# Ternary feed-forward layer: layer norm and layer in one block, rounding in groups of four batches, straight-line groups, second weights quantised on GpSimd

**Profile.** How to read it: one execution, slowest core, us unless ns; L and a number is a source line. 1 busy time by engine, 2 the same in 40 slices (tenths; PEclk the granted TensorE clock), 3 DMA queues, 4 the chain that set the end, 5 groups by cost and what they waited for, 6 DMA issues and landing times. The chain is left out here.

```text
span 2614.1 us, 57565 instructions
## 1 busy us (share of the span) xinstructions
PE 2394.8 (92%) x19853; PEld 1823.5 (70%) x19853; DVE 2092.8 (80%) x4399; ACT 1724.4 (66%) x4448; POOL 695.6 (27%) x895
## 2 busy tenths in 40 slices
PE   5976799999999946999999999698999999999798
PEld 3663477777777624677777777496777777776798
DVE  4457888888888778888888888578888888887766
ACT  2420377777777723677777777424777777776797
POOL 2000233333333101333333332254333333331000
PEclk9988899999999967999999999798999999999899
DMA  5620323323332201323323332103233233321100
GB/s 148 211 86 5 68 72 92 81 64 87 81 84 55 58 9 37 79 71 92 81 64 86 81 85 66 41 0 74 67 93 81 69 82 82 87 51 35 75 1 14
DMA packets 69849, 182.64 MB, mean 70 GB/s; under 512 B 14232, under 2 KB 41228, under 8 KB 69100
## 3 DMA queue, kind: packets, MB, share of 16 engines
q1 hardware_dynamic: 69584, 179.23, 27.7%
HBM read 71.34 MB, written 0.82 MB: 28 GB/s over the span
## 5 line engine op out<-in xcount | busy, mean ns | idle before, releaser
L937 DVE TENSOR_REDUCE attn_mx<-attn_pmax 100x1 f32<-100x484 f32 (+1 forms) x2304 | 1403.5, 653 | 238.6 <-PE attn_pmax L737 225.1
L1063 ACT ACTIVATE attn_pbuf<-attn_sc 128x400 f32<-128x400 f32 x2304 | 1048.6, 512 | 187.8 <-PE attn_sc L758 183.2
L737 PE MATMUL attn_pmax<-attn_T,attn_R 96*100 96x484 f32 (+1 forms) x2304 | 941.8, 411 | 2.3 <-ACT all_xnT L206 1.8
L758 PE MATMUL attn_sc<-attn_R,attn_T 100*128 100x400 f32 (+1 forms) x2304 | 818.4, 370 | 0.9 <-ACT attn_pbuf L1063 0.9
L737 PEld LDWEIGHTS attn_pmax<-attn_T,attn_R 96*100 96x100 f32 x2304 | 387.4, 169 | 169.7 <-DVE attn_mx L937 95.4
L758 PEld LDWEIGHTS attn_sc<-attn_R,attn_T 100*128 100x128 f32 (+1 forms) x2304 | 421.1, 184 | 89.1 <-ACT attn_pbuf L1063 28.5
L778 PE MATMUL attn_acc<-attn_pbuf,all_vaug 128*32 128x200 f32 x9312 | 477.3, 337 | 2.4 <-ACT attn_pbuf L1063 1.8
L778 PEld LDWEIGHTS attn_acc<-attn_pbuf,all_vaug 128*32 128x32 f32 x9312 | 261.9, 109 | 171.0 <-issue 98.0
L1139 POOL TENSOR_TENSOR attn_clo<-all_cT,attn_chi 128x362 fp32r<-128x362 f32 (+1 forms) x174 | 168.1, 966 | 369.5 <-ACT attn_chi L1025 369.2
L1133 POOL TENSOR_TENSOR attn_R<-attn_ms,all_mask 4x400 fp32r<-4x400 f32 x192 | 164.2, 855 | 271.9 <-ACT attn_ms L1052 268.5
L1125 POOL TENSOR_TENSOR attn_hl<-attn_qb,attn_hl 32x100 fp32r<-32x100 f32 x192 | 75.9, 395 | 588.4 <-ACT attn_hl L1046 588.2
(11 more groups left out here) (337 smaller groups left out, 3056.0 us busy)
## 6 DMA issues: line engine op xcount, KB each, us to landing
attn_T<-attn_khi SPq DMA_DIRECT2D x384, 180.5 KB, 3.8
all_cT<-in_ctxT SPq DMA_DIRECT2D x64, 722.0 KB, 4.2
attn_T<-attn_klo SPq DMA_DIRECT2D x192, 180.5 KB, 3.9
bidaf_cN<-in_ctx SPq DMA_DIRECT2D x16, 704.0 KB
ffn_w<-in_L_fc1T SPq DMA_DIRECT2D x1, 2048.0 KB, 7.8
ffn_w<-in_L_fc2T SPq DMA_DIRECT2D x1, 2048.0 KB, 12.1
ffn_bias<-in_L_bias SPq DMA_DIRECT2D x1, 1024.0 KB
all_X<-in_x SPq DMA_DIRECT2D x1, 800.0 KB
```

Source lines behind the costliest of these rows:

```text
L737: nc.tensor.matmul(pmax[0:S, k % MR, 0:MC[c]], R[0:KROWS, g, h, :], T[0:KROWS, par, g, at:at + MC[c]], start=True, stop=True).then_inc(max ...
L758: nc.tensor.matmul(sc[0:n, t % SR, 0:GQ], T[0:SROWS, par, g, t * P:t * P + n], R[0:SROWS, g, :, :].rearrange("p h s -> p (h s)"), start=Tr ...
L937: dve.tensor_reduce(mx[:, sp, h, c:c + 1], pmax[0:S, k % MR, 0:MC[c]], AX.X, ALU.max)\
L1063: act.activation(pbuf[:, place(g, t // 2), t % 2, :], sc[:, t % SR, 0:GQ], ACT.Exp)\
```

**Old kernel.**

| what | value |
|---|---|
| time, median of 3 | 2615.95 us |
| the profiled execution | 2615.96 us, span 2614.1 us |
| PE / DVE / ACT / POOL busy | 2394.8 / 2092.8 / 1724.4 / 695.6 us |
| DVE, last addition of the attention before, ends | 917.64 us |
| DVE, last addition of the ternary layer, ends | 1025.11 us |
| granted TensorE clock, 920 to 940 us | 0.50 |
| granted clock, 950:960, 960:970, 980:990, 1010:1020 | 1.00, 0.63, 0.68, 0.83 |
| 16 transposes of hidden values on PE, group 0 / group 1 | 1.96 / 3.65 us |
| 8 products that spread the factors on PE | 1.43 to 1.87 us |
| DVE, rounding of one weight matrix, 128x512, one step | 0.43 to 0.49 us |

**Task.**

```python
def act_quant(x):
    scale = 127.0 / jnp.clip(jnp.max(jnp.abs(x), axis=-1, keepdims=True), 1e-05)
    return jnp.clip(jnp.round(x * scale), -128, 127) / scale
def weight_quant(w):
    scale = 1.0 / jnp.clip(jnp.mean(jnp.abs(w)), 1e-05)
    return jnp.clip(jnp.round(w * scale), -1, 1) / scale
...
h = bit_linear(x, w1)                          # 128 -> 512
h = depthwise_conv1d(h.transpose(0, 2, 1), conv_w, conv_b)
h = h.transpose(0, 2, 1)
h = jax.nn.silu(h)
return bit_linear(h, w2)                       # 512 -> 128
...
x = x + _L1_ffn_ref(_layernorm(x, axis=-1), L1_ffn_w1, L1_ffn_conv_w, L1_ffn_conv_b, L1_ffn_w2)
```

**Patch.** The layer norm and the layer become one block. The 8-bit rounding of the layer norm goes by groups of four batches, and the first group's products and its convolution stand between the rounding of the second and the third group. The rounding of the second weights is moved from DVE to POOL, behind the layer norm's powers. The loop is written out, and `outer`, `factors`, the transposes and the products of groups past the last are left out.

```diff
-    def round_tokens(self, dve):
-        chain.after(dve.tensor_reduce(amax[:], XN[:], AX.X, ALU.max, apply_absolute_value=True))
-        ...
-        chain.after(dve.tensor_tensor(XN[:], XN[:], up[:].unsqueeze(2).to_broadcast([S, B, D]), ALU.mult))
-        chain.after(dve.tensor_scalar(XN[:], XN[:], ROUND, None, ALU.add))
-        ...
+    def round_group(self, dve, chain, i):
+        b = slice(4 * i, 4 * i + 4)
+        x, amax, inv, up, down = self.m.XN[:, b, :], self.amax[:, b], self.inv[:, b], self.up[:, b], self.down[:, b]
+        wide = [S, 4, D]
+        dve.wait_ge(self.xn_ready, 4 * i + 4)
+        chain.after(dve.tensor_reduce(amax, x, AX.X, ALU.max, apply_absolute_value=True))
+        chain.after(dve.tensor_scalar(amax, amax, 1e-5, None, ALU.max))
+        chain.after(dve.reciprocal(inv, amax))
+        chain.after(dve.tensor_scalar(up, inv, 127.0, None, ALU.mult))
+        chain.after(dve.tensor_tensor(x, x, up.unsqueeze(2).to_broadcast(wide), ALU.mult))
+        chain.after(dve.tensor_scalar(x, x, ROUND, None, ALU.add))
+        chain.after(dve.tensor_scalar(down, amax, 1.0 / 127.0, None, ALU.mult))
+        chain.after(dve.tensor_scalar(x, x, ROUND, 127.0, ALU.subtract, ALU.min))
+        dve.scalar_tensor_tensor(out=x, in0=x, scalar=-128.0, in1=down.unsqueeze(2).to_broadcast(wide),
+                                 op0=ALU.max, op1=ALU.mult).then_inc(self.rounded, 4)
...
-        layernorm_phase(nc, m, "ln3", quantize=True, prefetch=prefetch)
+        ln = LayerNorm(nc, m, Scope(nc, ctx, "ln3"), p_t, quantize=True)
...                                                     # TensorE
+            ln.tensor(pe, range(0, BG))
             pe.wait_ge(w_ready, 1)
-            for c in range(HC):
+            for c in range(2):
                 hidden(0, c)
+            ln.tensor(pe, range(BG, 2 * BG))
+            for c in range(2, HC):
+                hidden(0, c)
+            ln.tensor(pe, range(2 * BG, B))
+            pe.wait_ge(ln.xnT_ready, GROUPS)
             turn(0, 0)
             for c in range(2):
                 hidden(1, c)
-            fori_groups(pe, group)
+            for gi in range(GROUPS):
+                if gi + 1 < GROUPS:
+                    for c in range(2, HC):
+                        hidden(gi + 1, c)
+                factor_rows(gi)
+                if gi + 1 < GROUPS:
+                    turn((gi + 1) % 2, gi + 1)
+                if gi + 2 < GROUPS:
+                    for c in range(2):
+                        hidden(gi + 2, c)
+                down_products(gi)
...                                                     # ScalarE: copies of the layer norm between the middle taps
+            ln.scalar(act, [0])
+            middle(0, 0, [[], [1], [], [2, 3]])
+            for gi in range(1, GROUPS):
+                middle(gi % 2, gi)
...                                                     # VectorE
+            ln.statistics(dve, 0)
             dve.wait_ge(loaded, 64)
             for i, wt in enumerate(weights):
                 dve.tensor_reduce(asum[:, i:i + 1], wt, AX.X, ALU.add, apply_absolute_value=True)\
                    .then_inc(asum_ready, 1)
+            ln.statistics(dve, 1)
...
+            ln.normalise(dve, range(0, BG))
+            ln.round_group(dve, chain, 0)
...
+            ln.normalise(dve, range(BG, 2 * BG))
+            ln.round_group(dve, chain, 1)
             outer(0, 0)
+            ln.normalise(dve, range(2 * BG, B))
+            ln.round_group(dve, chain, 2)
+            ln.round_group(dve, chain, 3)
             factors(0, 0)
-            fori_groups(dve, group)
+            for gi in range(GROUPS):
+                if gi + 1 < GROUPS:
+                    outer((gi + 1) % 2, gi + 1)
+                rounding(gi)
+                if gi + 1 < GROUPS:
+                    factors((gi + 1) % 2, gi + 1)
+                add(gi)
+        @block.gpsimd
+        def _(pool):
+            ln.gpsimd(pool)
+            w2f = w2[:].rearrange("p c d -> p (c d)")
+            pool.wait_ge(winv_ready, 1)
+            pool.tensor_scalar(w2f, w2f, winv[:, 1:2], ROUND, ALU.mult, ALU.add).then_inc(w2_steps, 1)
+            pool.wait_ge(w2_steps, 1)
+            pool.tensor_scalar(w2f, w2f, ROUND, 1.0, ALU.subtract, ALU.min).then_inc(w2_steps, 1)
+            pool.wait_ge(w2_steps, 2)
+            pool.tensor_scalar(w2q[:], w2[:], -1.0, None, ALU.max).then_inc(w2_ready, 1)
```

More of the change, by code:

```diff
@@ L140, in normalise @@
                               ALU.subtract, ALU.mult).then_inc(self.xn_ready, 1)
-    def round_tokens(self, dve):
-        XN, amax, inv, up, down = self.m.XN, self.amax, self.inv, self.up, self.down
-        chain = Count(dve, self.own)
-        dve.wait_ge(self.xn_ready, B)
-        chain.after(dve.tensor_reduce(amax[:], XN[:], AX.X, ALU.max, apply_absolute_value=True))
[L147 to L150, removed]
-        chain.after(dve.tensor_tensor(XN[:], XN[:], up[:].unsqueeze(2).to_broadcast([S, B, D]), ALU.mult))
-        chain.after(dve.tensor_scalar(XN[:], XN[:], ROUND, None, ALU.add))
[L153 to L158, removed]
+    def round_group(self, dve, chain, i):
[13 more added lines that the diff above has]
+                                 op0=ALU.max, op1=ALU.mult).then_inc(self.rounded, 4)
     def vector(self, dve):
@@ L166, in vector @@
             self.normalise(dve, self.HALVES[h])
-        if self.quantize:
-            self.round_tokens(dve)
     def gpsimd(self, pool):
@@ L1348, in ternary_conv_ffn @@
 def ternary_conv_ffn(nc, m):
+    GROUPS = B // BG
+    HR = 2
     with ExitStack() as ctx:
@@ L1364, in ternary_conv_ffn @@
         diag = a.sb("diag", [S, BG, S])
-        hr = a.sb("hr", [P, 2, GT])
+        hr = a.sb("hr", [P, HR, GT])
         hq = a.sb("hq", [P, HC, BG, S], BF16)
         loaded, = a.sems("loaded")
-        def prefetch(sp):
-            for dst, name in ((w1[:], "L1_w1T"), (w2[:], "L1_w2T"), (cw[:], "L1_conv_w"), (cb[:], "L1_conv_b")):
-                sp.dma_start(dst, m.d[name]).then_inc(loaded, 16)
-        layernorm_phase(nc, m, "ln3", quantize=True, prefetch=prefetch)
         p_h = [a.psum(f"p_h{i}", [P, BG, P]) for i in range(2)]
         p_t = a.psum("p_t", [P, BG, BANK])
+        ln = LayerNorm(nc, m, Scope(nc, ctx, "ln3"), p_t, quantize=True)
         p_u = a.psum("p_u", [P, BANK])
@@ L1378, in ternary_conv_ffn, with _ @@
         (own, asum_ready, wsum, w_ready, h_psum, conv_mid, h_read, conv_done, hs_ready, hT_psum, amax_ready, diag_ready,
-         u_psum, scaled, rounded, hq_ready, down_ready, o_psum, added) = a.sems(
+         u_psum, scaled, rounded, hq_ready, down_ready, o_psum, added, winv_ready, w2_steps, w2_ready) = a.sems(
              "own asum_ready wsum w_ready h_psum conv_mid h_read conv_done hs_ready hT_psum amax_ready diag_ready "
-             "u_psum scaled rounded hq_ready down_ready o_psum added")
+             "u_psum scaled rounded hq_ready down_ready o_psum added winv_ready w2_steps w2_ready")
         block = ctx.enter_context(nc.Block())
[L1384 to L1388, removed]
+        @block.sync
+        def _(sp):
+            for dst, name in ((w1[:], "L1_w1T"), (w2[:], "L1_w2T"), (cw[:], "L1_conv_w"), (cb[:], "L1_conv_b")):
+                sp.dma_start(dst, m.d[name]).then_inc(loaded, 16)
         @block.tensor
@@ L1392, in hidden @@
             def hidden(gi, c):
-                pe.wait_ge(conv_done, HC * gi + c + 1)
+                if HC * gi + c >= 2:
+                    pe.wait_ge(conv_done, HC * gi + c - 1)
+                pe.wait_ge(ln.xnT_ready, gi + 1)
                 nc.tensor.matmul(p_h[c % 2][:, :, 0:S], w1q[:, c * P:(c + 1) * P],
-                                 m.xnT[:, bass.ds(BG * gi, BG), :], start=True, stop=True).then_inc(h_psum, 1)
+                                 m.xnT[:, BG * gi:BG * (gi + 1), :], start=True, stop=True).then_inc(h_psum, 1)
             def turn(par, gi):
                 pe.wait_ge(hs_ready, HC * (gi + 1))
-                pe.wait_ge(amax_ready, gi + 1)
+                if gi > 0:
+                    pe.wait_ge(amax_ready, gi)
                 for i in range(BG):
@@ L1403, in turn, with factor_rows @@
                 tr.then_inc(hT_psum, 1)
-            def group(par, gi):
-                for c in range(2, HC):
-                    hidden(gi + 1, c)
+            def factor_rows(gi):
                 pe.wait_ge(diag_ready, BG * (gi + 1))
-                pe.wait_ge(scaled, HC * (gi + 1))
+                if gi > 0:
+                    pe.wait_ge(scaled, HC * gi)
                 for i in range(BG):
@@ L1413, in group, with down_products @@
                 mm.then_inc(u_psum, 1)
-                turn(1 - par, gi + 1)
-                for c in range(2):
-                    hidden(gi + 2, c)
+            def down_products(gi):
+                pe.wait_ge(w2_ready, 1)
                 pe.wait_ge(hq_ready, HC * (gi + 1))
-                pe.wait_ge(added, BG * (gi + 1))
+                if gi > 0:
```

(63 more changed lines are left out.)

**Predicted.** The prediction took DVE to bound the ternary layer, about 107 of 2616 us. Its sum, 7.5 (tail) - 2.5 (head) - 0.5 = 4.5 us gained, gave 2611.5 us, range 2606.5 to 2616.

**Outcome.** About level: a run takes 0.28% less time than it did.

The changed kernel takes 2609.11 us (median of ten runs, 2606.45 to 2612.76) against 2615.82 us of the kernel before (ten runs): 6.7 us less, a ratio of 0.9972 with a 95% interval of 0.9964 to 0.998, which is 5.2 to 9.4 us. The profiled execution took 2608.93 us.

What follows compares the result with a forecast made beforehand.

Steps and rivals of the forecast that it cites:

- The tail: From the first factors to the next phase: last rounding starts 5 us earlier, discarded factors save 2.5; 7.5 us gained.
- Steady turns: The four steady turns of the layer's loop: they keep their 16 us each.
- The head: Layer norm's first statistics to first factors: rounding by groups costs 4 us more; first factors at 957 to 959, 2.5 lost.
- the wait at the dropped block edge: In the head, between layer norm and layer: merging the blocks takes 2.0 us off DVE.
- the second weights: In the head: rounding them on POOL takes 1.4 us off DVE.
- the wait for the first hidden products: In the head: this wait falls away, 2.5 us.
- Semaphores on POOL: At the block's end: POOL's longer list of semaphores to clear costs up to 1 us.

**Why the prediction came out as it did.**

The kernel gained 6.7 us where 4.5 was forecast (2609.11 against 2611.5 us), inside the range; the forecast had held a change within 0.2% more likely (0.54) than a faster kernel (0.42), and it is 0.28% faster. The main cause is the one named: the work of a group past the last that the loop did and threw away. With that work alone left out of the old kernel it took 2609.17 us, the time of the whole change; with that work alone put back into the changed kernel it took 2617.19, that of the kernel before (2616.34 in 25 runs beside it). Writing out the loop alone gave 2615.07, no gain clear of noise. Everything else in the change together is worth nothing that the times can show, so the parts below are read from one profiled execution of each kernel.

In the terms of the forecast's sum, the closeness of the number is in part luck. In the profiles of before and after, the layer itself became 3.6 us shorter where 4.5 was forecast (7.8 gained in the tail, 4.2 lost in the head), and 3.4 us of the gain lie outside the layer, for which the sum had no term. The head is the part from the layer norm's first statistics to the first factors, the largest value per token of the first group; the tail is the part from there to the next phase.

- **The tail, forecast 7.5 us.** The forecast was that the last rounding starts about 2 us after the last real factors, and that only the last products follow it. It starts 2.1 us after them. Dropping the work shortens the tail of the written-out loop from 69.12 to 62.52 us, 6.6 us, 0.9 less than forecast: the last products were put at 1.1 us, and DVE waits 2.04 for them. PE idles 5.3 us before them and the clock of that stretch is 0.50, 1.2 GHz; they take 1.95 us, and before the change they took 1.10, behind 1.26 us of idle time at a clock of 0.89 (1020 to 1025 us).
- **Steady turns, forecast unchanged.** This step failed, for the good. The changed kernel also reorders the rounding of the hidden values, which the description of the change does not name: two chunks are scaled before the first 8-bit step, where the old one let each step follow the one that it needs. Two turns of the changed kernel lie 16.07 us apart (990.61 to 1006.68), of the old kernel with only the group dropped 16.32 (988.89 to 1005.21): 0.25 us for each of four groups, 1.0 us. That brings the tail to 61.57, 7.8 us in all against the profile before.
- **The head, forecast 2.5 us lost.** The forecast's own place for the first factors, 957 to 959 against 956.11, is 0.9 to 2.9 us lost and 1.9 in the middle; the sum used 2.5. In the two profiles the head lost 4.2. But the old head takes 38.2 us or 40.6 by the clock alone, and the profiled execution of before was one with the high clock (1.00 from 950 to 960 us). With the clock at 0.50 in both, the new head took 43.09 us in the changed kernel with the group put back, and the old one 40.61 with only the group dropped: 2.5 us lost, in one pair of executions. The parts: four roundings of 3.9 us (3.7 forecast; the first took 4.8) instead of one of 10.7, and 3.3 us more of waiting at the end (5.92 against 2.62) for the last copies of the layer norm, SiLU and transposes, as forecast in kind; against that, the wait at the dropped block edge (2.0), the second weights (1.4) and the wait for the first hidden products (2.5). Missed were a wait of 1.39 us for the weights, which the old order met too late to notice, and POOL: the second weights taken off DVE (1.4 us) cost DVE 1.25 us of stretched steps. With these weights alone moved back to DVE, into its wait at the end of the head, the steps were short again and the kernel took 2609.12 us, as long as with them on POOL. The forecast also had DVE working nearly without a break; in the layer of before it was busy 89.9 of 107.2 us, and 9.7 of the rest lie in the head.
- **Semaphores on POOL, forecast up to 1 us.** POOL's first step of the next phase comes 2.9 us after the layer's last addition instead of 1.7, but DVE's normalising there starts 4.19 us into the phase in both: no cost is to be seen.

In the times, the changed kernel with the group put back is 0.85 us slower than the kernel before (2617.19 against 2616.34), and the interval reaches from 2 us gained to 2.6 lost. That holds the head's loss and the gain of the reordered rounding together, so the times alone do not show that the new head loses.

What stays open is the gain outside the layer. In the three profiled kernels with the group dropped the stretches before and behind the layer come to 2503.2 to 2504.4 us, in the three with it to 2505.8 to 2506.6. A part may lie at the start of the next attention. With the group dropped, PE stood idle 1.5 us before the attention's first product, and with it 4.0; from 4 to 6 us into the attention the granted clock was 0.85 to 1.00 without the group and 0.56 to 0.69 with it. The attention's first addition into X came 63.6, 64.5 and 64.9 us into it without the group, and 64.9, 65.0 and 65.3 with it. No run separates this from chance, and the rest is not explained.

**What to carry to other kernels.**

A software pipeline with a uniform loop body runs one stage ahead past its end; look at the last turn in the timeline, and take the price of its useless work from the stretch in which nothing else is left to hide it. Splitting a wide step into groups in order to overlap it pays its fixed costs again in every group (here four roundings of 3.9 us for one of 10.7); here one engine, DVE, did both the split step and much of what it should overlap with, and the times show no gain. Before a difference of 2 or 3 us in a stretch with an idle TensorE is put down to a change, look at the granted clock of both kernels there.

**What the runs showed of the hardware.**

Some steps of DVE were stretched while POOL rounded the second weights (926.43 to 930.81 in the changed kernel): a tensor_scalar step of 100x512 took 0.81 instead of 0.43 us, two of 100x4 took 0.40 and 0.45 instead of 0.17, and with the weights moved back to DVE all were short again. Not every step in the stretch was: a reduction over 512 columns and a product of 100x512 with both inputs in SBUF kept their 0.69 us, and a tensor_scalar step of 100x512 at 929.92, inside the third of POOL's three steps (929.21 to 930.81), kept its 0.43. The Trainium skill, "SBUF — State Buffer", section "Who interferes with whom", says that DVE and GpSimd share one pair of ports, that tensor_scalar can contend for it and that a reduction never does; the trace agrees with both (0.81 for 0.43 us, and the 0.69 of the reduction). The same section has the loser blocked until the whole instruction of the other is done. Here a DVE step that began at 927.43, inside a POOL step from 927.20 to 929.13, was done at 927.83. The measurement decides: by these records DVE lost 0.2 to 0.4 us in a step, not POOL's whole 1.93 us; when each engine held the ports they do not show.

The clock of a short stretch of PE work behind a long, nearly idle time differed between two kernels that run the same code there: 16 transposes of 128x100 took 1.96 us at 2.4 GHz or 3.65 at 1.2 GHz, and the layer's head, from the first statistics to the first factors, 38.2 or 40.6 us.
